# Layer normalisation, attention and an eight-expert layer on eight cores: value weights by another queue, partial sums and x exchanged at another distance

### What is the reference?

```python
xn = _layernorm(x)                       # x: 16 x 2048 x 1024, f32
q, k, v = xn @ Wq.T + bq, xn @ Wk.T + bk, xn @ Wv.T + bv   # 16 heads of 64
q, k = apply_rope(q) * scale, apply_rope(k)
attn = softmax(where(i < j, -100000, q @ k.T))             # causal
a = (attn @ v) @ Wo.T + bo
g = softmax(xn @ gate_w + gate_b)
w = where(g >= 0.1, g, 0); w = w / sum(w)
f = sum(w[:, e] * (xn @ expert_w[e] + expert_b[e]) for e in range(8))
return x + a + f
```

### What does the change do?

The first half of the value weights is loaded by SyncE's queue in four pieces of 512 KB as f32, behind x tiles 0 to 2, into a part of `R1` that is free then; GpSimd copies it to bf16 in eight pieces, and the first v product waits for each piece by itself. The wait for x tile 3 in SyncE's queue goes, and `gws` no longer stands behind the weights in GpSimd's queue. LAG_V goes from 2 to 1. In the attention, the load of x (icol 1) of a tile follows the store of the tile eight further on, not two, with eight semaphores for the stores instead of two.

```diff
-LAG_V = 2
+LAG_V = 1
+    wvf = R1[:, 4096:8192]
+    s_wf = [sem("wf%d" % i) for i in range(4)]
+    s_wc = sem("wc")
-    s_ps = [sem("ps0"), sem("ps1")]
+    s_ps = [sem("ps%d" % i) for i in range(8)]
@@ v_group
             if tt == 0:
-                t.wait_ge(s_wv[half], 16 * (s + 1))
+                if g > 0:
+                    t.wait_ge(s_wv[half], 16 * (s + half))
...
             for fc in range(NFC):
+                if g == 0:
+                    t.wait_ge(s_wc, fc + 1)
                 mm = t.matmul(bank[:, 0:512], xnT[:, fc * L + tt * 128: fc * L + (tt + 1) * 128],
@@ pool_program
-        g.wait_ge(s_x[1], 16)
-        load_v(0)
         g.dma_start(out=gws[:, :], in_=gw_d).then_inc(s_gw, 16)
+        for fc in range(NFC):
+            if fc % 2 == 0:
+                g.wait_ge(s_wf[fc // 2], 16)
+            g.tensor_copy(Z[:, fc * 512:(fc + 1) * 512], wvf[:, fc * 512:(fc + 1) * 512]).then_inc(s_wc, 1)
@@ sync_program
         for tt in range(NT):
             x_load(0, tt)
-            if tt == NFIRST - 1:
-                y.wait_ge(s_x[tt], 16)
+            if tt == 2:
+                for i in range(4):
+                    y.dma_start(out=wvf[:, i * 1024:(i + 1) * 1024],
+                                in_=wv_d[0, :, i * 1024:(i + 1) * 1024]).then_inc(s_wf[i], 16)
...
-                        back = tt - 2 if (icol, e) == (0, 7) else tt + 14 if (icol, e) == (1, 0) else NT
+                        back = tt - 8 if (icol, e) == (0, 7) else tt + 8 if (icol, e) == (1, 0) else NT
                         if 0 <= back < NT:
-                            y.wait_ge(s_ps[back % 2], 16 * (s * 8 + back // 2 + 1))
+                            y.wait_ge(s_ps[back % 8], 16 * (s * 2 + back // 8 + 1))
                             acc_load(s, 1, back)
                         if (icol, e) == (0, 7):
                             y.wait_ge(s_ac, GN[(s, 0, 7, tt)] + 1)
                             y.dma_start(out=part_d[s, tt * 128:(tt + 1) * 128, :],
-                                        in_=R1[:, tt * 512:(tt + 1) * 512]).then_inc(s_ps[tt % 2], 16)
+                                        in_=R1[:, tt * 512:(tt + 1) * 512]).then_inc(s_ps[tt % 8], 16)
```

### Where does the old version spend its time?

One profiled execution on the slowest core, in us unless ns is written; L12 is line 12 of the kernel. 1 busy time (PEld: TensorE's weight loads), 2 busy tenths in 40 slices (PEclk: granted clock), 3 DMA queues, 4 the chain that ended last, 5 costly groups with the idle time before them and its releaser, 6 DMA issues.

```text
span 1821.7 us, 39438 instructions; the slowest of 8 cores (1802.2 to 1821.7 us)
## 1 busy us (share of the span) xinstructions
PE 1751.6 (96%) x14492; PEld 806.6 (44%) x14578; DVE 827.6 (45%) x1477; ACT 908.1 (50%) x1554; POOL 189.8 (10%) x186
## 2 busy tenths in 40 slices
PE   4999999999999999999999999999999998999999
PEld 2444444444444444445444344444444444444444
DVE  5677434444344334643216773334333343344443
ACT  4422487777877781004311335787777876700000
POOL 0366200000000000000005660000000000000000
PEclk9999999999999999999999999999999999999999
DMA  9545502121226425253624544122111264152133
GB/s 255 94 91 116 162 6 47 34 48 37 49 48 164 94 49 133 42 93 79 176 109 96 109 94 127 26 37 37 25 37 37 49 132 92 34 141 47 25 97 134
DMA packets 105015, 150.44 MB, mean 83 GB/s; under 512 B 58880, under 2 KB 59136, under 8 KB 98176
## 3 DMA queue, kind: packets, MB, share of 16 engines
q1 hardware_dynamic: 97056, 97.18, 19.3%
q0 software_dynamic: 7776, 50.74, 16.6%
HBM read 156.07 MB, written 25.30 MB: 100 GB/s over the span
## 4 chain that ended last, share of the span: by engine, by line
PE 87%; issue 4%; DVE 3%; DMA 2%; SPq 1%; POOL 1%; ACT 1%; another core or an unknown queue 0%; DVEq 0%; POOLq 0%; ACTq 0%
PE P L383 31%; PE P L363 23%; PE P L476 9%; PE P L412 6%; PE P L432 6%; PE P L315 6%; PE P L440 3%; DVE s_R L617 2%; DMA s_kT<-s_R 1%; SPq L1071 1%; DMA s_gws<-gw 1%; PE P L358 1%; PE P L338 1%; PE P L300 1%; DVE s_st L556 0%
## 5 line engine op out<-in xcount | busy, mean ns | idle before, releaser
L918 ACT ACTIVATE s_Z<-P,s_negm 128x512 bf16<-128x512 f32 (+3 forms) x1280 | 698.6, 625 | 207.4 <-PE P L412 202.7
L617 DVE SCALAR_TENSOR_TENSOR s_R<-P,s_wcol,s_R 128x512 f32<-128x512 f32 x512 | 369.4, 748 | 562.0 <-PE P L383 380.7
L383 PE MATMUL P<-s_w,s_xnT 64*128 64x512 bf16 x5120 | 611.3, 378 | 13.0 <-DVE s_R L617 12.3
L383 PEld LDWEIGHTS P<-s_w,s_xnT 64*128 64x128 bf16 x5120 | 264.3, 94 | 273.7 <-issue 61.0
L363 PE MATMUL P<-s_w,s_xnT 128*128 128x512 bf16 x1504 | 332.3, 379 | 4.0 <-DVE s_R L617 2.4
L476 PE MATMUL P<-s_xnT,s_w 128*128 128x512 bf16 x1002 | 225.0, 379 | 6.1 <-DVE s_R L728 3.6
L363 PEld LDWEIGHTS P<-s_w,s_xnT 128*128 128x128 bf16 x1536 | 149.3, 98 | 183.1 <-issue 6.1
L412 PE MATMUL P<-s_qo,s_kT 64*128 64x512 bf16 (+3 forms) x1280 | 201.7, 347 | 6.8 <-ACT s_Z L918 3.0
L432 PE MATMUL P<-s_Z,s_vh 128*32 128x512 bf16 (+3 forms) x2560 | 180.0, 351 | 4.5 <-issue 4.5
L939 POOL DMA_DIRECT2D s_w<-wex x36 | 19.2, 533 | 1329.9 <-PE P L383 981.5
L476 PEld LDWEIGHTS P<-s_xnT,s_w 128*128 128x128 bf16 x1024 | 97.4, 98 | 131.7 <-issue 19.1
(11 more groups left out here) (92 smaller groups left out, 829.9 us busy)
## 6 DMA issues: line engine op xcount, KB each, us to landing
s_w<-wex POOLq DMA_DIRECT2D x36, 1024.0 KB, 9.4
s_R<-x SPq DMA_DIRECT2D x64, 256.0 KB, 5.1
s_kT<-x SPq DMA_DIRECT2D x16, 512.0 KB, 5.7
s_w<-wqk POOLq DMA_DIRECT2D x8, 1024.0 KB, 10.7
s_kT<-s_R SPq DMA_DIRECT2D x128, 64.0 KB, 2.0
s_qo<-s_R SPq DMA_DIRECT2D x128, 64.0 KB, 2.1
s_XS<-rec SPq DMA_DIRECT2D x32, 256.0 KB, 4.2
part<-s_R SPq DMA_DIRECT2D x32, 256.0 KB, 4.2
```

What stands on the lines that cost most here:

```text
L383: return t.matmul(P[tt % 2][:, 0:512], xnT[lo:lo + 64, fc * L + tt * 128: fc * L + (tt + 1) * 128], W[ld % 2][lo:lo + 64, fc * 512:(fc + 1 ...
L617: v.scalar_tensor_tensor(a, bank[:, 0:512], wcol[:, tt * 8 + e: tt * 8 + e + 1], a, op0=ALU.mult, op1=ALU.add).then_inc(s_ac, 1)
L918: a = sc.activation(pt(m, kp, h)[:, off:512], P[2 + kp * 2 + h][:, off:512], AF.Exp, bias=negm[:, c:c + 1])
```

### How fast was the old version?

| what | us |
|---|---|
| median of 3 runs | 1814.36 (1812.86 to 1973.94) |
| profiled execution, its own time | 1823.24 |
| its span, slowest core (core 4) | 1821.7 |
| spans of the eight cores | 1802.2 to 1821.7 |
| TensorE busy, core 4 | 1751.6 (96%) |
| VectorE, ScalarE, GpSimd busy | 827.6, 908.1, 189.8 |

### What did the forecast say?

Outside its first 70 us the kernel was taken as bound by TensorE. About 3 us at the start and 1 us in the middle sum to 4 us of 1814.4; predicted 1810.5 us, range 1804 to 1817.

### What happened to the run time?

Change in run time: +0.94%.

| | us |
|---|---|
| before, median | 1814.26 (1812.86 to 1814.36) |
| after, median of 4 runs | 1828.82 (1827.04 to 1831.32) |
| ratio after to before | 1.0094, 95% interval 1.0082 to 1.0106 |
| profiled execution after: span of the slowest core (core 4) | 1829.8 |
| spans of the eight cores after | 1815.2 to 1829.8 |

A further execution of the kernel before took 1973.94 us: now and then the cores of a die run at a lower granted clock, and such executions are left out of all medians here.

A forecast was written before the change was run, and what follows sets the result against it.

The forecast's parts named there:

- The middle: Attention, expert 0 of icol 1: reloading x eight tiles behind the stores keeps SyncE's queue free, 1 us gained on slowest core.
- counter-case: Strongest opposite case: GpSimd's copies at their bound, loop turn 0.8 us longer, x loads delay an icol 1 eviction 3 us: 1818.
- The start: Before the q and k projections: 5.2 - 2.4 - 1.5 + 1.9 makes them begin about 3 us earlier than 71.68.
- The first term: First v product: weights arrive sooner by SyncE's queue, so it ends near 21.5 instead of 26.7, some 5.2 us sooner.
- one and a half turns of 6.99: Loop behind the first v product: two tiles per turn, 6.74 us before, with 0.25 us added by LAG_V 1.
- 0.25: Same loop: with LAG_V 1 each product waits for ScalarE's copy, 0.25 us more in each of six turns.
- 2.4 + 1.5 - 1.9: LAG_V 1: loop starts one product later (2.4), six longer turns (1.5), one product fewer after the last transpose (1.9 back).

### Why was the prediction wrong?

The main cause: the other half of x comes back too late in the middle of the attention, since its loads, issued eight tiles behind the stores, are in flight together with 1 MB of expert weights. With this reload alone the kernel took 1823.55 us against 1811.72 (ratio 1.0076, 1.0051 to 1.0101), with the new start alone 1819.68 (1.0044), with both 1828.82 (1.0094). By these medians the reload costs 11.8 us alone and 9.1 on top of the start; the start costs 8.0 alone and 5.3 on top of the reload. Alone they add up to more than the 17.1 us of both, and why was not taken apart.

- **The middle was forecast 1 us faster and was 9 to 12 us slower: this step failed.** The prediction looked at what the wait on a store does to SyncE's queue and not at when each load is due. Eight tiles behind, the loads of tiles 4 to 7 were issued at 593 to 602 us on core 4, where they had been issued at 575 to 582; the eviction of tiles 4 and 5 of expert 0 was due near 611. The four loads took 12.0 to 20.4 us, where they had taken 3.5 to 4.9; that of tile 7 landed last, and VectorE waited 12.5 us for it, TensorE 6.45 us for VectorE. All cores had this wait in both sequences, and by the profiles the attention lost 5.1 and 5.8 us in the mean of the cores. The prediction's counter-case named this very wait, at 3 us and as the less likely end, with a time of 1818 us outside the stated range; its size is what was missed. Nor was the 1 us of gain shown: the wait of 7.97 us in the kernel before was put down to SyncE's queue by argument alone, and VectorE and ScalarE came out of it at the same moment, 602.05, while the loads that the eviction needed had landed some 30 us before.
- **Why the loads were slow there.** At 593.8 the 1 MB of weights for the expert after the next starts in GpSimd's queue. It took 20.5 us to land on core 4, against a median of 9.2 over the kernel, and the twelve loads of x from 590 to 630 us had a median of 10.6 (transfers, KB each, median us to landing):

```profile
s_R<-x SPq DMA_DIRECT2D x12, 256.0 KB, 10.6
s_w<-wex POOLq DMA_DIRECT2D x1, 1024.0 KB, 20.5
```

  With this load held back by eight tiles, and nothing else changed beside the reload, the loss disappeared (ratio 0.9977 to the kernel before, 0.9962 to 0.9993). With the reload four tiles behind the stores, and the weights where they were, it disappeared as well (1.0003, 0.9992 to 1.0014). So two things are needed for the loss: loads that are due soon, and the weights in flight with them. The Trainium skill, page "DMA: Bandwidth & Descriptors", section "Queues, rings and completion order", says that each DMA engine takes turns between the queues that have work for it, packet by packet; the trace agrees so far as loads in SyncE's queue and weights in GpSimd's slowed each other down; the turns themselves are not seen in it.
- **The clock took a further part.** After TensorE had done nothing from 615 to 620 us on core 4, it was granted half of its clock, the lower of its two levels, 1.2 GHz (view by stretch; the granted clock is the third figure from the end):

```profile
615.00:620.00 5.00, 0.00 (x0) 0.00 (x0) 0.24 (x1) 1.23 (x2) 0.00 (x0) 0.83 1.04 350
620.00:625.00 5.00, 3.69 (x18) 1.58 (x20) 1.17 (x2) 0.00 (x0) 0.00 (x0) 0.50 1.03 271
625.00:630.00 5.00, 5.00 (x58) 2.25 (x56) 2.60 (x4) 4.29 (x8) 0.00 (x0) 0.99 0.09 32
```

  The next pair of evictions came 7.6 us later (619.75 to 627.35) instead of 5.9: 1.7 us more. Over whole executions the mean granted clock of the cores was 0.9965 with the reload alone (without the one of 1837.09 us) and 0.9996 before it; on 1812 us that is an estimate of at most 5.6 us, since TensorE also stood still in part of that time. The Trainium skill, page "TensorE: Matmul & The Clock Gate", Part 1, says that an idle array falls to 1.2 GHz; these rows agree.
- **The start was forecast 3 us earlier and came 3.4 us later.** The first term was right: the first product was to end near 21.5 and ended at 20.2, the copies being faster than their bound. What stands behind it was mis-sized. The weights went ahead of x tiles 3 to 15, and tile 3 landed at 19.4; its moments had been taken at 13.9 before. VectorE then had the moments of several tiles to take in a row (8.72 us busy from 20 to 30, before 6.02), and the fourth product, which the prediction's terms (21.5 us and one and a half turns of 6.99) put at an end near 32, began at 31.1 and ended at 34.6: it took 3.52 us where a product at full clock takes 1.90, and the mean granted clock from 30 to 40 us was 0.83. And with LAG_V 1 a turn took 7.02 us instead of 6.57, 0.45 more, not 0.25. The parts by themselves: LAG_V 1 alone, which the prediction's terms (2.4 + 1.5 - 1.9) put at 2.0 us, started the projections at 74.4 against 70.2, 4.2 us later, and made the kernel 0.17% slower. The new way of the weights with LAG_V 2, put at 5.2 us earlier, started them at 71.0, 0.8 us later, and made it 0.19% slower.
- **What stays open.** The new start costs more in the time than at the begin of the projections: 8.0 us against 3.2 with LAG_V 1, 3.5 against 0.8 with LAG_V 2. Where the rest lies is not shown, since the cores' later stretches vary by some us from profile to profile. The clock may be part of it: over whole executions its mean was 0.9974 and 0.9978, against 0.9996 and 0.9995 for the kernel before in the same runs, an estimate of up to 4.0 and 3.1 us on 1812 us. And with the weights held back the stores to HBM still took 12.8 us in the median; what else crowds that stretch (the softmax sums, their reciprocals, the stores themselves) was not taken apart.

### What carries over to other kernels?

Before a load is moved back in a queue, write down for it the time of issue, its landing in the busiest stretch (not its median over the kernel), and the time at which it is due; a wait that paces a queue may also be what gets the loads out early. Look for large transfers of another queue that start at the same step of the program, here the next weights at the very change of output half: moving either one out of the other's way took the whole loss of the reload away. And where a stream feeds a loop, putting another transfer ahead of it delays each stage behind: the first product came 6 us earlier, and the last one 1.6 us later on the same core.

### What did the runs show of the hardware?

- Loads of 256 KB issued within 8 us of the 1 MB of weights took 12.0 to 20.4 us to land, while the loads of tiles 0 to 7 in the kernel before, issued ahead of those weights, landed in 3.3 to 5.1 us.
- GpSimd's copy of 128x512 from f32 to bf16 took 0.59 us, less than half of its two-input operation on the same shape (1.27 us).
- In the kernel before, VectorE and ScalarE of core 4 both resumed at 602.05 us after waits that the profile gives to no engine of the core, 7.97 and 3.14 us long, in the same crowded stretch. On what they waited was not shown.
